# A two-layer graph attention kernel on eight cores: layer 1's second projection in halves of two batches, output norm steps on GpSimd, new orders on every engine

## The chip, the cores and the metric

The kernel runs on one Trainium2 chip, on all eight of its cores. Each core takes eight of the 64 batches and shares nothing with the others. The metric is device time in microseconds of the slowest core, as the median of several runs.

## The reference

Each batch has 128 tokens of 384 features and a 128x128 adjacency matrix of zeros and ones. Two layers of graph attention run one after the other, then a residual with a layer norm:

```
for l in range(2):
    m_left  = h @ W_left[l].T
    m_right = h @ W_right[l].T
    u_left  = h @ m_left.T  / sqrt(384)
    u_right = h @ m_right.T / sqrt(384)
    u = u_left on and above the diagonal, u_right below it      (where adj is set)
    e = exp(u) * adj
    attention = e / (sum(e, axis=2) + 1e-10)
    h_lin = h @ W_lin[l].T + b_lin[l]
    h = relu(layer_norm(attention @ h_lin, ln_a[l], ln_b[l]))   # (z - mean) / (std + 1e-3) * a + b
out = layernorm(x + h)
```

Everything is fp32.

## The kernel before

A core works on NG = 2 groups of G = 4 batches, 512 tokens in a group. There are four "steps" n: (layer 0, group 0), (layer 0, group 1), (layer 1, group 0), (layer 1, group 1). Batches are counted k = 0 to 15 over both layers, so k = 8 to 15 is layer 1, and 12 to 15 its second group, whose projection is step 3.

Every matrix product is done in three passes on numbers split into a high part (rounded to the matmul's format) and a low part (the rest): high x high, high x low, low x high. So each operand costs an operation on ScalarE that writes the high part, and one on VectorE that subtracts it from the full value and writes the low part.

The pieces of work on TensorE are these. `project(n, t)`: tile t of step n, 0 to 2 for the left and 3 to 5 for the right weights, 128 output features by 512 tokens, 3 chunks of features by 3 passes, 9 matmuls of 512 columns. `linear(k)`: h_lin of one batch, 9 matmuls of 384 columns. `scores(k)`: both sides of one batch, 9 matmuls of 256 columns. `context(k)`: attention times h_lin, 3 matmuls of 386 columns (the last two give the row's degree sum). `transpose(g, hc)`: h back to feature-major order after layer 0.

Results of project, linear and transpose go through a ring of three PSUM tiles; context has three banks, the scores two. A matmul group waits until its bank is drained (`tile_drained`), which VectorE reports with the low part or the bias addition.

Each engine runs a list written out by hand, and the lists hold the order of everything; the queues are strictly in order. ScalarE's list has `m_high` (line 572), `hlin_high` (583), the transposed h (592, 594), `exponent`, `attention_high`, `normalise` (610), `squares` (617), a table load for roots (623), `out_squares` (633), `output` (650). VectorE's has `m_low` (850), `hlin_bias` (861), `hlin_low` (868, 871), merging and gating of scores, `ln_stats`, and in layer 1 `gained` (950), `scale_offset` (957), `relu_residual` (965), `out_mean` (972), `out_variance` (986), `out_shifts` (1000), and for the last batch `out_statistics` (978, 981) and `late_output` (1006). GpSimd computes roots by a power of 0.5 (`ln_root`, 1220) and of -0.5 (`out_rstd`, 1226). Norm values are worked out per span: batches in pairs, spans 0 to 6, and batches 14 and 15 alone, spans 7 and 8.

At the start the SyncE queue sends for the first left weights, the first third of x, the first right weights, and so on; then the linear weights, bias, adjacency and the second group's x (`x1_landed`), which ScalarE and VectorE split with `second_x_high` (553) and `second_x_low` (794). TensorE warms up on 17 matmuls of a filled tile and then runs `project_first`, the step 0 projection ordered by arrival of the inputs. `bias_sum` is a row sum of the second layer's bias.

Of the kernel before, what the change touches and what calls it, by code (L numbers as in the profile page):

```python
# [4 lines left out]
F32 = mybir.dt.float32  # L5
# [11 lines left out]
HC = H // P  # L17
TOK = G * S
# [8 lines left out]
SIDES = 2  # L27
# [14 lines left out]
assert NG == 2 and L == 2 and G == 4  # L42

# [30 lines left out]
def scores_before(k):  # L74
# [6 lines left out]

TILES = [
# [5 lines left out]
    ("m", 3, 3), ("m", 3, 4), ("m", 3, 5), ("lin", 12), ("lin", 13), ("lin", 14), ("lin", 15),  # L88
# [23 lines left out]
def m_number(n, t):  # L112
    return n * SIDES * HC + t


def build(nc, x_tok, x_feat, adj_pair, w_feat, b_lin, ln_feat, gain_in, offset_in, identity_in,
          triangles_in, out):
    ctx = ExitStack()
    with ctx:
# [147 lines left out]
        out_var_done = sem("out_var_done")  # L267
# [3 lines left out]
        out_shift_done = sem("out_shift_done")  # L271
# [4 lines left out]
        root_done = sem("root_done")  # L276
        out_scale_done = sem("out_scale_done")

# [5 lines left out]
        def drained_after(engine, key):  # L284

            engine.wait_ge(tile_drained[TILE_BANK[key]], tiles_before(key) + 1)

# [45 lines left out]
        def _(pe):  # L333
# [58 lines left out]

            def linear(k):
# [22 lines left out]
            def scores(k):  # L416
# [56 lines left out]
            project(1, 0)  # L473
            linear(3)
            project(1, 1)
            context(0)
            context(1)
            project(1, 2)
            project(1, 3)
            context(2)  # L480
            project(1, 4)
            context(3)
            project(1, 5)
            linear(4)
            linear(5)
            linear(6)
            scores(4)
            transpose(0, 0)
            transpose(0, 1)
            scores(5)  # L490
            scores(6)
            transpose(0, 2)
            linear(7)
            scores(7)
            project(2, 0)
            project(2, 1)
            project(2, 2)
            context(4)
            context(5)
            project(2, 3)  # L500
            project(2, 4)
            project(2, 5)
            context(6)
            context(7)
            linear(8)
            scores(8)
            scores(9)
            linear(9)
            linear(10)
            transpose(1, 0)  # L510
            transpose(1, 1)
            scores(10)
            scores(11)
            transpose(1, 2)
            linear(11)
            context(8)
            project(3, 0)
            project(3, 1)
            context(9)
            context(10)  # L520
            project(3, 2)
            context(11)
            project(3, 3)
            project(3, 4)
            project(3, 5)
            linear(12)
            scores(12)
            scores(13)
            linear(13)
            scores(14)  # L530
            scores(15)
            context(12)
            context(13)
# [6 lines left out]
        def _(act):  # L540
            def first_weights_high(c, kind):
# [27 lines left out]
            def m_high(n, t):  # L569
                key = ("m", n, t)  # L570
                act.wait_ge(tile_full, TILE_NUMBER[key] + 1)
                nc.scalar.activation(m_hi[:, t % HC, t // HC, :], place(key)[:], ACT.Copy)\  # L572
                  .then_inc(m_hi_done, 1)
# [56 lines left out]
            def out_squares(k):  # L630
                g, b = group(k), place_in_group(k)
                act.wait_ge(mean_done, k - LAYER1 + 1)
# [14 lines left out]
            def output(k):  # L647
                g, b = group(k), place_in_group(k)
                act.wait_ge(out_shift_done, span_of(k) - FIRST_OUT_SPAN + 1)
# [3 lines left out]

            first_weights_high(0, LEFT)
            first_weights_high(0, RIGHT)
            first_weights_high(1, LEFT)
            first_weights_high(1, RIGHT)
            first_weights_high(2, LEFT)
            first_weights_high(2, RIGHT)
# [3 lines left out]
            m_high(0, 2)  # L663
# [626 lines left out]
```

## Time and profile before

| | us |
|---|---|
| median of 3 runs | 121.72 |
| the three runs | 121.40, 121.72, 122.25 |
| the profiled execution, its own time | 123.08 |
| its span on the slowest core (core 6) | 121.3 |
| spans of the other cores | 118.7 to 120.1 |
| TensorE busy in core 6 | 110.2 (91%) |
| VectorE busy | 87.8 (72%) |
| ScalarE busy | 66.5 (55%) |
| GpSimd busy | 8.6 (7%) |

Profile figures are of one execution, which was some 1.4 us longer than the median of the runs. Spans count from the first to the last instruction of a core; the execution's own time has 1.8 us around the longest. Matmuls overlap, so their durations are longer than the distance from one start to the next.

### The profile page before, as it was taken

Reading aid. Unit: us, or ns where it says so; the run is one execution under the profiler, and the core shown is the slowest. Engines: PE = TensorE matmul, PEld = TensorE weight load, DVE = VectorE, ACT = ScalarE, POOL = GpSimd, SP = SyncE. Lnnn points to the kernel's source line nnn. Section 1 sums busy time; section 2 is a strip of 40 time slices with the busy share of each in tenths; the row PEclk is TensorE's granted clock in tenths of the full one; section 3 lists DMA queues with packets and bytes.
Section 4 is the critical chain, followed back from the end, with each engine's and each line's share of the span. In section 5 each row is a group of like instructions: output and inputs, shape, how many; then the busy total and the mean of one; then the engine's idle time right before and its main releaser. Section 6 shows DMA issues by size and latency. Waiting matters only on the chain.

```text
span 121.3 us, 1701 instructions; the slowest of 8 cores (118.7 to 121.3 us)
## 1 busy us (share of the span) xinstructions
PE 110.2 (91%) x595; PEld 99.6 (82%) x595; DVE 87.8 (72%) x231; ACT 66.5 (55%) x138; POOL 8.6 (7%) x22
## 2 busy tenths in 40 slices
PE   6899999999999999999999999999999999998000
PEld 6778888999988889999888899999888899996000
DVE  1458449496957797566998773869679986999980
ACT  4144339420744433797482740597753725889890
POOL 3000000000003002000000302000022020140010
PEclk9999999999999999999999999999999999999965
DMA  3999999998000007000070000000000000300306
GB/s 88 177 285 326 327 342 257 274 186 89 12 0 3 0 5 249 10 0 3 6 253 5 0 0 0 0 0 0 5 0 0 0 3 0 130 0 0 130 13 251
DMA packets 4184, 10.40 MB, mean 86 GB/s; under 512 B 592, under 2 KB 2128, under 8 KB 4176
## 3 DMA queue, kind: packets, MB, share of 16 engines
q1 hardware_dynamic: 4176, 10.29, 30.2%
q8 instruction: 5, 0.08, 0.3%
q14 instruction: 3, 0.02, 0.1%
HBM read 8.72 MB, written 1.57 MB: 85 GB/s over the span
## 4 chain that ended last, share of the span: by engine, by line
PE 85%; DVE 5%; DMA 3%; ACT 2%; issue 1%; SPq 0%; DVEq 0%
PE tile L337 17%; PE tile L335 17%; PE tile L336 17%; PE tile L356 7%; PE c_bank L356 5%; PE u_bank L337 5%; PE u_bank L336 5%; PE u_bank L335 5%; DMA x_in<-x_feat_dram 3%; PE tile L458 2%; PE c_bank L440 2%; PE c_bank L447 2%; PE c_bank L442 2%; ACT L623 1%; DVE z L957 1%
## 5 line engine op out<-in xcount | busy, mean ns | idle before, releaser
L572 ACT ACTIVATE m_hi<-tile 128x512 fp32r<-128x512 f32 x21 | 12.5, 596 | 20.3 <-PE tile L337 17.8
L337 PE MATMUL tile<-ht_hi,w_lo 128*128 128x512 f32 x54 | 21.2, 393 | 0.0
L335 PE MATMUL tile<-ht_hi,w_hi 128*128 128x512 f32 x54 | 21.2, 392 | 0.0
L336 PE MATMUL tile<-ht_lo,w_hi 128*128 128x512 f32 x54 | 21.1, 391 | 0.0
L335 PE MATMUL tile<-w_hi,ht_hi 128*128 128x384 f32 x48 | 16.4, 341 | 0.0
L850 DVE TENSOR_TENSOR m_lo<-tile,m_hi 128x512 fp32r<-128x512 f32 x21 | 14.2, 684 | 2.9 <-ACT m_hi L572 2.6
L337 PE MATMUL tile<-w_hi,ht_lo 128*128 128x384 f32 x48 | 16.2, 337 | 0.0
L336 PE MATMUL tile<-w_lo,ht_hi 128*128 128x384 f32 x48 | 16.2, 337 | 0.0
L335 PE MATMUL u_bank<-m_hi,ht_hi 128*128 128x256 f32 x48 | 13.7, 286 | 0.0
L337 PE MATMUL u_bank<-m_hi,ht_lo 128*128 128x256 f32 x48 | 13.6, 282 | 0.0
L336 PE MATMUL u_bank<-m_lo,ht_hi 128*128 128x256 f32 x48 | 13.6, 282 | 0.0
L337 PEld LDWEIGHTS tile<-ht_hi,w_lo 128*128 128x128 f32 x54 | 10.1, 188 | 2.2
L336 PEld LDWEIGHTS tile<-ht_lo,w_hi 128*128 128x128 f32 x54 | 10.1, 188 | 1.8
L335 PEld LDWEIGHTS tile<-ht_hi,w_hi 128*128 128x128 f32 x54 | 10.2, 188 | 1.8
L861 DVE TENSOR_TENSOR hlin<-tile,bias 128x384 f32<-128x384 f32 x14 | 7.8, 555 | 4.8 <-PE tile L337 4.8
L610 ACT ACTIVATE z<-c_bank,ln_shift,ln_scale 128x384 f32<-128x384 f32 x8 | 5.1, 668 | 8.2 <-DVE ln_shift L942 8.2
L337 PEld LDWEIGHTS u_bank<-m_hi,ht_lo 128*128 128x128 f32 x48 | 9.2, 191 | 0.0
L336 PEld LDWEIGHTS u_bank<-m_lo,ht_hi 128*128 128x128 f32 x48 | 9.2, 191 | 0.0
L336 PEld LDWEIGHTS tile<-w_lo,ht_hi 128*128 128x128 f32 x48 | 9.0, 188 | 0.2
L335 PEld LDWEIGHTS u_bank<-m_hi,ht_hi 128*128 128x128 f32 x48 | 9.2, 191 | 0.0
L335 PEld LDWEIGHTS tile<-w_hi,ht_hi 128*128 128x128 f32 x48 | 9.0, 188 | 0.2
L583 ACT ACTIVATE hlin_hi<-hlin 128x384 fp32r<-128x384 f32 x14 | 7.2, 520 | 3.4 <-DVE hlin L861 3.4
(104 smaller groups left out, 216.8 us busy)
## 6 DMA issues: line engine op xcount, KB each, us to landing
residual<-x_tok_dram SPq DMA_DIRECT2D x2, 768.0 KB, 4.4
z<-w_feat_dram SPq DMA_DIRECT2D x6, 192.0 KB, 5.6
residual<-w_feat_dram SPq DMA_DIRECT2D x2, 576.0 KB, 15.1
out_dram<-residual SPq DMA_DIRECT2D x3, 384.0 KB, 2.4
adj<-adj_pair_dram SPq DMA_DIRECT2D x2, 512.0 KB, 10.9
x_in<-x_feat_dram SPq DMA_DIRECT2D x3, 256.0 KB, 5.7
x_in<-x_feat_dram SPq DMA_DIRECT2D x1, 768.0 KB, 11.4
hlin<-w_feat_dram SPq DMA_DIRECT2D x1, 576.0 KB, 8.5
```

The source lines that it names most:

```text
L335: nc.tensor.matmul(dst, lhs_hi, rhs_hi, start=first, stop=False)
L336: nc.tensor.matmul(dst, lhs_hi, rhs_lo, start=False, stop=False)
L337: return nc.tensor.matmul(dst, lhs_lo, rhs_hi, start=False, stop=last)
L356: return nc.tensor.matmul(place(("m", 0, side * HC + oc))[:], w[:, 0, side, hc, chunk(oc)], x[:, hc, :], start=hc == 0 and part == 0, stop ...
L440: nc.tensor.matmul(dst, att_hi[:, b], hlin_hi[:, b, :], start=True, stop=False)
L442: nc.tensor.matmul(dst, att_lo[:, b], hlin_hi[:, b, :], start=False, stop=False)
L447: nc.tensor.matmul(dst, att_hi[:, b], hlin_lo[:, b, :], start=False, stop=True)\
L572: nc.scalar.activation(m_hi[:, t % HC, t // HC, :], place(key)[:], ACT.Copy)\
L583: nc.scalar.activation(hlin_hi[:, b, 0:H], source, ACT.Copy).then_inc(hlin_hi_done, 1)
L610: nc.scalar.activation(z[group(k)][:, place_in_group(k), :], c_bank[k % C_BANKS][:, 0:H], ACT.Identity, bias=ln_shift[:, k:k + 1], scale=l ...
L850: nc.vector.tensor_tensor(m_lo[:, t % HC, t // HC, :], place(key)[:], m_hi[:, t % HC, t // HC, :].bitcast(F32), ALU.subtract)\
L861: nc.vector.tensor_tensor(hlin[:, place_in_group(k), :], place(key)[:, 0:H], bias[:, k // LAYER1, :], ALU.add).then_inc(tile_drained[TILE_ ...
```

## The change

Step 3's projection is no longer six tiles of one side by 512 tokens. Its tiles are ("half", h, c): output features c, both sides, and the 256 tokens of batches 2h and 2h + 1 of the group. Each takes 2 x 3 x 3 = 18 matmuls of 256 columns. Its eviction on each engine is one operation of 512 columns, as before. Scores 12 and 13 need only the three tiles of half 0, scores 14 and 15 those of half 1.

The output norm's variance and shift of spans 4, 5 and 6 move from VectorE to GpSimd, where they stand before and after the power. The mean is worked out once per span instead of once per batch (and `out_squares` waits for the span's). Shifts of spans 7 and 8 stay on VectorE.

The orders of TensorE, ScalarE and VectorE are new in most places from the first operations on. On TensorE linear 3 and 4 and contexts 0 and 1 go ahead of step 1's projection, linear 8 and 9 and contexts 4 to 6 into the first tiles of step 2's, and contexts 12 and 13 ahead of scores 14 and 15. On ScalarE the second x's first part goes ahead of the high part of tile 3 of step 0. On VectorE the first x goes ahead of the first weights' low part.

```diff
+            def project_half(h, c):
+                key, g = ("half", h, c), step_group(LAST_STEP)
+                hi, lo = ht_hi[g], ht_lo[g]
+                bank_free(key)
...
+                for side in range(SIDES):
+                    for hc in range(HC):
+                        if h == 0 and c == 0 and side == 0:
+                            drained_after(pe, ("ht", g, hc))
+                        last = passes(half_place(h, c)[:, side], w_hi[:, 1, side, hc, chunk(c)],
+                                      w_lo[:, 1, side, hc, chunk(c)], hi[:, hc, half_tokens(h)],
+                                      lo[:, hc, half_tokens(h)], hc == 0, hc == HC - 1)
+                last.then_inc(tile_full, 1)
...
-                    if first_of_group:
+                    if n == LAST_STEP and place_in_group(k) % 2 == 0:
+                        drained_after(pe, ("half", place_in_group(k) // 2, hc))
+                    elif n < LAST_STEP and first_of_group:
                         drained_after(pe, ("m", n, HC + hc))
...
+            def m_half_high(h, c):
+                key = ("half", h, c)
+                act.wait_ge(tile_full, TILE_NUMBER[key] + 1)
+                nc.scalar.activation(m_hi[:, c, :, half_tokens(h)], half_place(h, c), ACT.Copy)\
...
+            def m_half_low(h, c):
+                key = ("half", h, c)
+                dve.wait_ge(m_hi_done, m_half_number(h, c) + 1)
+                nc.vector.tensor_tensor(m_lo[:, c, :, half_tokens(h)], half_place(h, c),
+                                        m_hi[:, c, :, half_tokens(h)].bitcast(F32), ALU.subtract)\
...
+            def out_mean(s):
+                k0, k1 = SPANS[s]
+                dve.wait_ge(summed_done, k1 - LAYER1)
+                nc.vector.tensor_scalar(minus_mean[:, k0:k1], out_sum[:, k0:k1], -1.0 / H, None, ALU.mult)\
...
+            def out_variance(s):
+                pool.wait_ge(out_squares_done, k1 - LAYER1)
+                nc.gpsimd.tensor_scalar(out_var[:, k0:k1], out_square_sum[:, k0:k1], 1.0 / H, OUT_EPS,
...
+            def out_shifts(s):
+                pool.wait_ge(out_scale_done, s - FIRST_OUT_SPAN + 1)
+                nc.gpsimd.tensor_tensor(out_shift[:, k0:k1], minus_mean[:, k0:k1], out_scale[:, k0:k1], ALU.mult)\
```

TensorE's new list, from step 0's scores on (the old one is in the lines printed above):

```
scores 0-3, linear 3, linear 4, context 0, context 1, linear 5, project(1,0), project(1,1), context 2,
project(1,2), context 3, project(1,3), project(1,4), project(1,5), transpose(0,0), linear 6,
transpose(0,1), scores 4-6, transpose(0,2), scores 7, linear 7, project(2,0), project(2,1), linear 8,
context 4-6, linear 9, project(2,2), project(2,3), context 7, project(2,4), project(2,5), linear 10,
transpose(1,0), transpose(1,1), scores 8, 9, transpose(1,2), scores 10, 11, linear 11, context 8, 9,
linear 12, half(0,0), context 10, 11, half(0,1), half(0,2), linear 13, half(1,0), scores 12, 13,
half(1,1), half(1,2), context 12, 13, scores 14, 15, linear 14, linear 15, context 14, 15
```

The beginning and the end of the other lists:

```diff
 ScalarE, step 0
             m_high(0, 2)
+            second_x_high(0)
             m_high(0, 3)
             m_high(0, 4)
-            second_x_high(0)
             second_x_high(1)
             m_high(0, 5)
 VectorE, the start, and step 0
-            first_weights_low(0, LEFT)
             first_x_high(0)
+            first_weights_low(0)
             first_x_low(0)
...
             m_low(0, 4)
+            bias_sum()
+            m_low(0, 5)
```

```
ScalarE from half 1 on, new:
m_half_high(1,0), out_squares 9, 10, hlin_high 13, out_squares 11, exponent 6, output 8,
attention_high 6, output 9, m_half_high(1,1), m_half_high(1,2), squares 12, 13, output 10, 11,
exponent 7, 8, attention_high 7, 8, hlin_high 14, root_table, hlin_high 15, squares 14, ln_root 7,
out_squares 12, squares 15, out_squares 13, ln_root 8, out_squares 14, output 12, out_root 7,
output 13, out_root 8, output 14
VectorE after the low part of linear 15, new:
out_mean 6, row_eps 14, gained 14, ln_scales 7, scale_offset 14, relu_residual 14, row_eps 15,
gained 15, out_mean 7, ln_scales 8, scale_offset 15, relu_residual 15, out_statistics 15,
out_scales 7, out_shifts 7, out_scales 8, late_output 15
VectorE in step 2, new (a part):
ln_stats 4, ln_stats 5, m_low(2,1), hlin_bias 8, ln_scales 2, second_weights_low(RIGHT), hlin_bias 9,
ln_shifts 2, ln_stats 6, ln_stats 7, m_low(2,2)
```

## Rows read from the trace of the kernel before

**Rows 1.** The cores: span and granted TensorE clock.
```profile
core 5: 120.1 us, clock 0.969
core 6: 121.3 us, clock 0.978
```

**Rows 2.** Core 6 in stretches: busy us (instructions) by engine, clock, DMA share, GB/s.
```profile
60.00:110.00 50.00, 50.00 (x284) 45.96 (x283) 40.34 (x118) 30.52 (x71) 5.34 (x7) 1.00 0.07 24
110.00:121.30 11.30, 1.91 (x9) 1.11 (x7) 7.58 (x31) 7.62 (x21) 0.69 (x1) 0.76 0.28 106
```

**Rows 3.** Timeline of core 6, TensorE: start, duration in us, what, idle time before.
```profile
57.29 0.39 PE L335 MATMUL tile<-ht_hi,w_hi 128*128 128x512 f32 x1
57.52 0.39 PE L336 MATMUL tile<-ht_lo,w_hi 128*128 128x512 f32 x1
...
101.82 0.28 PE L337 MATMUL u_bank<-m_hi,ht_lo 128*128 128x256 f32 x1
101.94 0.34 PE L335 MATMUL tile<-w_hi,ht_hi 128*128 128x384 f32 x1
102.12 0.34 PE L336 MATMUL tile<-w_lo,ht_hi 128*128 128x384 f32 x1
...
111.44 0.41 PE L440 MATMUL c_bank<-hlin_hi,att_hi 128*128 128x386 f32 x1 [0.48 <-ACT hlin_hi L583]
```

**Rows 4.** Timeline of core 6, ScalarE, the tail.
```profile
109.42 1.28 ACT L623 ACT_TABLE_LOAD   x1
...
110.82 0.47 ACT L583 ACTIVATE hlin_hi<-tile 128x384 fp32r<-128x384 f32 x1
...
114.36 0.19 ACT L633 ACTIVATION_READ_ACCUMULATOR z<-residual,minus_mean 128x1 f32 x1
```

**Rows 5.** Timeline of core 6, VectorE, the tail.
```profile
111.33 0.56 DVE L871 TENSOR_TENSOR hlin_lo<-tile,hlin_hi 128x384 fp32r<-128x384 f32 x1 [0.23 <-ACT hlin_hi L583]
...
112.66 0.54 DVE L965 SCALAR_TENSOR_TENSOR residual<-z,residual 128x384 f32<-128x384 f32 x1
...
115.32 0.62 DVE L957 SCALAR_TENSOR_TENSOR z<-z,ln_scale,offset 128x384 f32<-128x384 f32 x1
...
115.97 0.56 DVE L965 SCALAR_TENSOR_TENSOR residual<-z,residual 128x384 f32<-128x384 f32 x1
...
116.56 0.56 DVE L978 BATCH_NORM_STATS2 out_stats<-residual 128x6 f32<-128x384 f32 x1
...
117.90 0.48 DVE L1006 TENSOR_SCALAR residual<-residual,out_moments,out_scale 128x384 f32<-128x384 f32 x1
```

**Rows 6.** Groups of core 6 by shape: count, busy us, mean ns, idle before.
```profile
L335 PEld LDWEIGHTS tile<-ht_hi,w_hi 128*128 128x128 f32 x54 | 10.2, 188 | 1.8
...
L799 DVE TENSOR_TENSOR w_lo<-residual,w_hi 128x1152 fp32r<-128x1152 f32 x2 | 2.7, 1350 | 0.0
```

**Rows 7.** Timeline of core 6, GpSimd, and VectorE beside its first power.
```profile
0.73 0.10 POOL L1229 MEMSET half<- 128x2 f32 x1 [0.29 <-POOLq L1274]
...
37.48 0.91 POOL L1220 TENSOR_TENSOR root<-moments,half 128x2 f32<-128x2 f32 x1 [35.90 <-DVE moments L923]
...
107.61 0.69 POOL L1220 TENSOR_TENSOR root<-square_sum,half 128x2 f32<-128x2 f32 x1 [0.85 <-ACT z L617]
...
37.32 0.53 DVE L868 TENSOR_TENSOR hlin_lo<-hlin,hlin_hi 128x384 fp32r<-128x384 f32 x1
```

**Rows 8.** Timeline of core 1, VectorE and TensorE, the start.
```profile
4.90 0.42 DVE L774 CAST ht_hi<-x_in 128x512 fp32r<-128x512 f32 x1
...
5.38 0.50 PE L356 MATMUL tile<-ht_hi,w_hi 128*128 128x512 f32 x1 [0.51 <-DVE ht_hi L774]
```

**Rows 9.** The second x: ScalarE of core 1, ScalarE and TensorE of core 5.
```profile
19.52 1.15 ACT L553 ACTIVATE ht_hi<-x_in 128x512 fp32r<-128x512 f32 x2 [1.49 <-DMA x_in<-x_feat_dram]
...
22.01 1.15 ACT L553 ACTIVATE ht_hi<-x_in 128x512 fp32r<-128x512 f32 x2 [3.50 <-DMA x_in<-x_feat_dram]
...
24.43 0.39 PE L335 MATMUL u_bank<-m_hi,ht_hi 128*128 128x256 f32 x1 [0.47 <-DVE m_lo L850]
```

More of the change, by code:

```diff
@@ L17 @@
 HC = H // P
+LAST_STEP = 3
 TOK = G * S
@@ L42 @@
 assert NG == 2 and L == 2 and G == 4
+FIRST_WEIGHTS = [(c, k) for c in range(HC) for k in (LEFT, RIGHT)]
 def group(k):
@@ L286, in drained_after, with half_tokens, half_place @@
             engine.wait_ge(tile_drained[TILE_BANK[key]], tiles_before(key) + 1)
+        def half_tokens(h):
+            return slice(h * 2 * S, (h + 1) * 2 * S)
+        def half_place(h, c):
+            return place(("half", h, c))[:].rearrange("p (side s) -> p side s", side=SIDES)
         def score_place(k):
@@ L492, in _ @@
             transpose(0, 2)
+            scores(7)
             linear(7)
-            scores(7)
             project(2, 0)
             project(2, 1)
-            project(2, 2)
+            linear(8)
             context(4)
             context(5)
+            context(6)
+            linear(9)
+            project(2, 2)
             project(2, 3)
+            context(7)
             project(2, 4)
             project(2, 5)
[L503 to L508, printed above, removed]
             linear(10)
@@ L511, in _ @@
             transpose(1, 1)
+            scores(8)
+            scores(9)
+            transpose(1, 2)
             scores(10)
             scores(11)
-            transpose(1, 2)
             linear(11)
             context(8)
-            project(3, 0)
-            project(3, 1)
             context(9)
+            linear(12)
+            project_half(0, 0)
             context(10)
-            project(3, 2)
             context(11)
[L523 to L526, printed above, removed]
+            project_half(0, 1)
+            project_half(0, 2)
+            linear(13)
+            project_half(1, 0)
             scores(12)
             scores(13)
-            linear(13)
+            project_half(1, 1)
+            project_half(1, 2)
+            context(12)
+            context(13)
             scores(14)
             scores(15)
-            context(12)
-            context(13)
             linear(14)
@@ L757, in _ @@
             ln_root(7)
-            output(11)
+            out_squares(12)
             squares(15)
-            out_squares(12)
+            out_squares(13)
             ln_root(8)
-            out_squares(13)
             out_squares(14)
+            output(12)
             out_root(7)
-            output(12)
             output(13)
@@ new lines, in _ @@
+            hlin_bias(11)
+            hlin_bias(12)
+            attention_low(5)
+            row_eps(9)
+            hlin_low(11)
+            gained(9)
+            m_half_low(0, 0)
+            row_eps(10)
+            ln_scales(4)
+            row_eps(11)
+            scale_offset(8)
+            scale_offset(9)
+            relu_residual(8)
+            ln_scales(5)
+            gained(10)
+            m_half_low(0, 1)
+            scale_offset(10)
+            m_half_low(0, 2)
+            relu_residual(9)
```

408 lines of the change are left out of this document (196 added, 212 removed), and 7 rows, old and new, of the table TILES.

## The prediction

> **What bounds the kernel now.** I read the page first, then the cores, the busy time in stretches, the timelines of TensorE, ScalarE, VectorE and GpSimd, and last the start of each core. The cores come first because the time is that of the slowest: core 6 has 121.3 us, core 5 has 120.1 [rows 1], the other six lie between 118.7 and 119.3. The reader should see in the stretches that TensorE is busy for 50.00 of 50 us from 60 to 110, at the full granted clock (its 2.4 GHz level), and for only 1.91 us of the last 11.3 [rows 2]. From the first real matmul to the last projection no pause stands in core 6's timeline. So nothing that ScalarE, VectorE or GpSimd save in the middle can bring time; only three places can: the start, the number and length of the matmuls, and the tail after TensorE.
>
> The length of a matmul is read from the distance between two starts, not from its own duration, as they overlap. With 512 columns it is 57.52 - 57.29 = 0.23 us (0.229 over nine), with 256 columns 101.94 - 101.82 = 0.12 us (0.119 over nine), with 384 columns 102.12 - 101.94 = 0.18 (0.175 over nine) [rows 3].
>
> The tail is a relay: the last projection is followed by the copy of it on ScalarE (110.82), which has stood behind a table load of 1.28 us (109.42) [rows 4]; then its low part on VectorE (111.33), the last context (111.44, after 0.48 us of idle TensorE), its squares on ScalarE, and then six microseconds in which VectorE works nearly without a gap until the last output starts at 117.90 [rows 3 to 5]. The store ends the span 2.9 us after that output's end.
>
> **The change part by part.**
> (a) *Halves.* A projection tile of 9 matmuls of 512 columns becomes one of 18 of 256 columns, six times. 18 x 0.119 - 9 x 0.229 = 0.08 us, times 6 = +0.5 us, all on the path, since TensorE has no pause. The shape of the new matmuls is that of the scores, which the trace shows, so the price is nearly certain. The evictions stay six of 512 columns on either engine. I take the two-sided destination at the same price.
>
> (b) *TensorE's order.* A permutation costs nothing unless a wait is not met. I walked the new lists of all three engines with the steps of the trace (from start to start, less than the durations, as neighbours overlap: VectorE 0.60 us for a low part, 0.47 for 384 columns, 0.34 for 256; ScalarE 0.49, 0.41, 0.31). Context 0 comes 2.5 us earlier, at 32.3; its low attention is done at 31.2. Thin places are in the third projection step. The work ahead of its first tile is the same set as before, so it begins at 57.29 again [rows 3]. Then 2 tiles, linear 8, contexts 4 to 6 and linear 9 put the third tile at 57.29 + 4.12 + 3.14 + 1.59 = 66.1, where its bank is drained at 65.9; the fourth at 68.2 wants the low part of the right weights, which VectorE starts after the root of span 2, at 66.6, and which takes 1.35 us [rows 6]: 67.95. Both are met by some 0.2 us. The last halves are drained at 105.5, wanted at 105.8. With an error of 0.2 us in each such place I put 0 to 0.6 us on stalls, and take 0.1. Scores 14 and 15 now end 1.1 us closer to their contexts, but these still come 3.5 us after: the low part of attention 7 is done at 109.7 and wanted at 110.9.
>
> (c) *Tail.* Two contexts (1.06 us) move ahead of the last scores, so the norms of batches 12 and 13 start earlier. TensorE ends the last projection 0.5 later than now. The table load moves only 0.2 us: ScalarE now has attention 8 ahead of the copy of batch 14. So the last copy starts at 111.0 (now 110.82), its low part at 111.5 (now 111.33). From there the sum of batch 13 (0.54 us, at 112.66 today), one mean, a variance and a shift leave the list [rows 5]. I counted the rest: 112.0 mean, row term, gain product (0.06, 0.07, 0.47), two small steps with a wait (0.47), offset to sum 0.65 (as 115.32 to 115.97), sum 0.48; row term, product, mean and small steps again (0.07, 0.47, 0.06, 0.48), so that the last offset starts at 115.28 (now 115.32), the sum at 115.93 (115.97), the statistics at 116.52 (116.56), the output at 117.86 (117.90) [rows 5]. Four fewer operations win little, as the waits of one operation for the one before lie open in their place. In other words, the end stays where it is: the tail gives back the 0.5 us of (a). Error 0.4 either way.
>
> (d) *Norm operations on GpSimd.* Three variances and three shifts leave VectorE. No such operation on GpSimd is in the trace. Its fill takes 0.10 us, its power of the same two columns 0.69, in one case 0.91 [rows 7]. I take 0.3 us, nearer to the fill, as it is the power that is heavy. In the last use the chain variance, power, shift then takes 0.1 + 0.3 + 0.7 + 0.3 + waits 0.1 = 1.5 us after the squares of batch 13. These now end at 114.55 [rows 4]; out_squares(13) will end near 114.05, as the ScalarE list has it. The output of batch 12 can then start at 115.55, while ScalarE is busy with the squares of batch 14 to 115.6 anyway: hidden. With 0.69 to 0.91 each the chain ends at 116.3 to 116.8, two outputs of 0.60 and a root behind it, so the last root starts at 117.8 to 118.3 instead of 117.4: + 0.4 to 0.9 us. With 0.10 it costs nothing. It can't gain, as ScalarE is the later one. The GpSimd part for span 4 stands ahead of attention 6 on ScalarE (output(8) is queued before it, TensorE's context 12 waits for that); the chain may last 3 us there before context 12 at 104.2 feels it.
>
> The 0.91 us case began at 37.48, while VectorE had run a subtraction of two SBUF tensors since 37.32; the one of 107.61 took 0.69 [rows 7]. The Trainium skill, "GPSIMD Engine Reference", Specifications, says that GpSimd shares its SBUF interfaces with VectorE and contends with VectorE instructions that have two SBUF inputs. The trace agrees with it here (0.22 us). It speaks against this change, since three operations in a row are exposed instead of one; by it the chain of the tail would be up to 0.4 us longer, still near ScalarE's own 115.6. The same page, section Instruction dispatch, gives about 6 us for the first call of a freshly loaded kernel; the first power here shows nothing of the kind.
>
> (e) *The start.* VectorE converts x before the low part of the first weights. In core 1 x was converted right behind that low part, at 4.90, with no wait of its own, and TensorE idled 0.51 us until 5.38 [rows 8]. x had landed earlier, so up to 0.5 us is won in such a core. In core 6 x landed at 5.2, after that low part: nothing. As the slowest core counts, I take 0, and keep -0.4 for the range.
>
> (f) *The second x.* ScalarE now converts its first part ahead of the fourth tile of step 0; today after the fifth. The DMA of it is what decides: in core 1 ScalarE already idled 1.49 us for it (19.52), in core 5 3.50 us (22.01), and there TensorE stood 0.47 us before the third part of scores 0, for the last low part of step 0 [rows 9]. In the new order that core would have: conversion 22.01, tiles 3 and 4 copied by 23.1 and 23.6, second conversion, tile 5 copied 24.03 to 24.62, its low part after the bias sum (0.46) 24.82 to 25.5, so the matmul of 24.43 starts at 25.6: +1.15 us in a core whose x lands late. In core 1 the same chain ends 3.5 us after landing, at 23.05, wanted at 23.3: covered. In core 6 covered also (x was there before 20.18).
>
> Sum for the profiled execution (123.08 us, its span 121.3 and 1.8 around): + 0.5 (a) + 0.1 (b) - 0.5 (c: it starts 0.5 late and ends in place) + 0 (d) + 0 (e) + 0 (f, core 6) = + 0.1; with half of the thin places missed + 0.3. I take + 0.3: 123.4. The median of the runs, 121.72, lies 1.36 below the profiled one, whose core 6 got its first real matmuls late and slowly; the same sum on it gives 122.0.
>
> **The rivals.**
> *A core whose second x lands late becomes the slowest.* For it: one core of eight had it, and it was the second slowest, 120.1 us. On 121.72 a typical slowest span is 119.9, so such a core may well be the one that counts. It decides as soon as x lands more than some 0.3 us later than in core 1. Price 1.15 + 0.1 to 0.3: 123.1 us. Against it: where a core begins as core 6 does here, that still covers it (120.1 + 1.3 = 121.4 beside 121.5).
> *GpSimd is dear.* At 0.7 to 0.9 us an operation the tail is 0.4 to 0.9 longer: 122.6. If only a first use were dear, above 3 us, context 12 would wait.
> *The start and the tail both give.* -0.4 for x, nothing missed, the tail 0.3 better than I count: 0.5 - 0.5 - 0.4 - 0.3 = -0.7, 121.0 us. More isn't to be had: the relay behind the last copy is a chain of dependent steps.
> *The halves are dearer than scores.* Weights are loaded twice as often, 188 ns each [rows 6]; at 256 columns the scores show that they hide. If they didn't, 108 matmuls at 0.188 instead of 0.119 would be + 7.5 us; no row of 256 columns shows it.
>
> **How the numbers follow.** Forecast (tail gives the halves back) 0.50, 121.4 to 122.7; late x 0.26, 122.7 to 123.9; dear GpSimd 0.10, 122.2 to 123.3; start and tail 0.13, 120.6 to 121.4; dear halves 0.01. 1% is 1.2 us, about what a measurement of this kernel can tell from no change (its three runs spread over 0.85 us): below 120.5 or above 122.9. Faster by over 1%: about 0.06, from the last third of the third rival and the spread. Slower: 0.8 of late x, 0.3 of GpSimd, 0.01 of halves and 0.05 of the forecast's upper end: 0.29. Range 120.9 to 123.7.
>
> **What would show it.** (a) starts of the half matmuls 0.12 us apart, six tiles in 12.9 us instead of 12.4. (b) TensorE still at 50.00 of 50 us, no idle entry from 20 us on. (c) the last projection of TensorE ends 0.5 later against the first linear tile, the last output of VectorE keeps its place. (d) variance and shift rows of GpSimd, and output(12) behind ScalarE's own work, not behind GpSimd. (e) TensorE's first matmul nearer to the warm-up's end. (f) ScalarE idle for x ahead of the fourth tile, and TensorE idle at scores 0 in the core where x is latest. Wrong I would be if the stalls at (b) add up in a row, or if the tail is bound by a step that I counted as hidden.

## The result, and the profile after

| | before | after |
|---|---|---|
| median of 11 runs each, us | 121.88 | 122.90 |
| lowest to highest | 121.40 to 122.43 | 121.78 to 123.58 |
| ratio of the times | | 1.0071, 95% interval 1.0046 to 1.0096 |
| the profiled execution | 123.08 (span 121.3, core 6) | 122.33 (span 120.6, core 5) |
| mean span of single cores | 119.50 +- 0.06 (77 cores, in later runs of this kernel) | 119.97 +- 0.08 (the 88 cores of these runs) |
| of them above 120.5 us | 3% | 26% |

The change made the kernel 0.7% slower, some 0.9 us. That is within the 1% that counts as no difference, and inside the range. But it is not the time of the forecast's main case (121.4 to 122.7). It lies in the case of the late second x (122.7 to 123.9).

In many later runs one die had a lower granted clock, so the comparisons below use the spans of single cores, and only of those whose mean clock was above 0.95. +- is one standard error.

The last two rows of the table say where to look. The mean core lost 0.47 us, the slowest core 0.9 (before's spans are of other runs than its times, which makes the first figure the looser one). A kernel whose cores are above 120.5 in 26% of cases has such a core among eight in nearly every run (if independent, 1 - 0.74^8 = 91%), and 10 of the 11 runs had one; with 3% it is one run in five. So I read two things: what every core pays, and what a few pay.

The cores of the profiled execution, and core 6 in the stretches of [rows 2] (the last one 1.3 us shorter):

```profile
core 0: 119.1 us, clock 0.978
...
core 5: 120.6 us, clock 0.970
core 6: 120.0 us, clock 0.971
core 7: 120.1 us, clock 0.979
```
```profile
60.00:110.00 50.00, 49.91 (x336) 48.02 (x334) 38.57 (x108) 30.02 (x69) 5.69 (x11) 1.00 0.09 33
110.00:120.00 10.00, 0.94 (x3) 0.48 (x3) 6.17 (x22) 5.67 (x18) 1.16 (x3) 0.65 0.20 79
```

TensorE is as full as before from 60 to 110 (the 0.09 us is the gap ahead of the last context); a pause, if there is one, is earlier.

*What every core pays.* I call a core clean if it counts by its clock and TensorE stood nowhere in step 0. TensorE takes the same time in all clean cores. From the start of the first linear tile (core 6: 20.18 before, 18.52 after) I count the time to the landmarks of the tail. The rows of before are in [rows 3 to 5]; after, in core 6, these are the starts on TensorE, ScalarE, VectorE and GpSimd, in that order:

```profile
18.52 0.41 PE L352 MATMUL tile<-w_hi,ht_hi 128*128 128x384 f32 x1
...
102.17 0.28 PE L352 MATMUL tile<-ht_hi,w_hi 128*128 128x256 f32 x1
102.29 0.28 PE L353 MATMUL tile<-ht_lo,w_hi 128*128 128x256 f32 x1
...
107.32 0.34 PE L354 MATMUL tile<-w_hi,ht_lo 128*128 128x384 f32 x1
...
110.24 0.41 PE L475 MATMUL c_bank<-hlin_hi,att_hi 128*128 128x386 f32 x1 [0.33 <-ACT hlin_hi L625]
```
```profile
107.51 0.31 ACT L647 ACTIVATE att_hi<-delta 128x128 fp32r<-128x128 f32 x1 [0.42 <-DVE delta L952]
107.73 0.47 ACT L625 ACTIVATE hlin_hi<-tile 128x384 fp32r<-128x384 f32 x1
108.22 1.28 ACT L665 ACT_TABLE_LOAD   x1
...
109.62 0.47 ACT L625 ACTIVATE hlin_hi<-tile 128x384 fp32r<-128x384 f32 x1
...
114.13 0.69 ACT L695 ACTIVATE residual<-residual,out_shift,out_scale 128x384 f32<-128x384 f32 x1
```
```profile
106.66 0.61 DVE L1010 SCALAR_TENSOR_TENSOR z<-z,ln_scale,offset 128x384 f32<-128x384 f32 x1
107.19 0.29 DVE L952 TENSOR_TENSOR delta<-expd,adj 128x128 f32<-128x128 f32 x1
...
116.44 0.48 DVE L1052 TENSOR_SCALAR residual<-residual,out_moments,out_scale 128x384 f32<-128x384 f32 x1
```
```profile
112.66 0.27 POOL L1263 TENSOR_SCALAR out_var<-out_square_sum 128x2 f32<-128x2 f32 x1 [7.52 <-ACT z L675]
113.01 0.69 POOL L1269 TENSOR_TENSOR out_scale<-out_var,minus_half 128x2 f32<-128x2 f32 x1
113.78 0.20 POOL L1275 TENSOR_TENSOR out_shift<-minus_mean,out_scale 128x2 f32<-128x2 f32 x1
```

| us after the first linear tile, core 6 | before | after | forecast |
|---|---|---|---|
| last matmul of batch 14's linear tile | 88.16 | 88.80 (+0.64) | +0.5 |
| copy of that tile on ScalarE | 88.54 | 89.21 (+0.67) | |
| table load of ScalarE | 89.24 | 89.70 | +0.2 |
| copy of the last projection | 90.64 | 91.10 (+0.46) | +0.18 |
| last context | 91.26 | 91.72 (+0.46) | |
| last output | 97.72 | 97.92 (+0.20) | -0.04 |

The half matmuls start 0.12 us apart. The last copy and the last context come 0.46 later, and the relay behind the copy is 0.26 shorter (6.82 instead of 7.08). So each clean core pays 0.20.

*What a few pay.* Core 5, the slowest, took 99.39 us for the same stretch, core 7 98.68; the other six 97.84 to 97.95. TensorE, ScalarE and VectorE of core 5, where ScalarE's first line and VectorE's first line each wait for a transfer:

```profile
19.40 0.34 PE L354 MATMUL tile<-w_hi,ht_lo 128*128 128x384 f32 x1
20.51 0.45 PE L352 MATMUL tile<-w_hi,ht_hi 128*128 128x384 f32 x1 [0.77 <-DVE m_lo L896]
20.79 0.34 PE L353 MATMUL tile<-w_lo,ht_hi 128*128 128x384 f32 x1
...
24.33 0.28 PE L354 MATMUL u_bank<-m_hi,ht_lo 128*128 128x256 f32 x1
24.73 0.39 PE L352 MATMUL u_bank<-m_hi,ht_hi 128*128 128x256 f32 x1
```
```profile
21.18 0.64 ACT L589 ACTIVATE ht_hi<-x_in 128x512 fp32r<-128x512 f32 x1 [4.43 <-DMA x_in<-x_feat_dram]
21.72 1.07 ACT L608 ACTIVATE m_hi<-c_bank 128x512 fp32r<-128x512 f32 x2
22.67 0.63 ACT L589 ACTIVATE ht_hi<-x_in 128x512 fp32r<-128x512 f32 x1
23.19 0.60 ACT L608 ACTIVATE m_hi<-c_bank 128x512 fp32r<-128x512 f32 x1
```
```profile
19.14 0.74 DVE L889 COPY_PREDICATED adj<-triangles,adj 128x512 f32<-128x512 uint32 x1 [1.38 <-DMA adj<-adj_pair_dram]
19.78 1.27 DVE L896 TENSOR_TENSOR m_lo<-tile,m_hi 128x512 fp32r<-128x512 f32 x2
```

The second linear tile waits for its bank, drained by `m_low(0, 1)`. In the new order that stands behind `gates(0)`, which waits for the adjacency; before, the gate stood behind the last tile's low part. The distance 19.40 to 20.51 is 1.11 where 0.175 is normal: 0.93 lost, of which the idle entry shows 0.77, as matmuls overlap. The next distance is 0.28 (+0.10). Later, 24.33 to 24.73 loses 0.28 and the one behind it 0.10 again; this one is x's chain. Together 1.4 of the 1.48 us, 1.03 of it at the stall by the gate. Lesson for reading: the loss of a stall is the distance of starts, not the idle entry.

### The profile page after: what moved, and what is told of

It is laid out like the page before. It is cut to its first block, busy times and chain, and to the rows that moved or that the text cites. A ratio compares the mean times of both kernels' runs of the same rounds, so it can differ in the third digit from the quotient of the medians.

```text
span 120.6 us, 1806 instructions; the slowest of 8 cores (119.1 to 120.6 us)
## 1 busy us (share of the span) xinstructions
PE 109.2 (91%) x649; PEld 100.2 (83%) x649; DVE 86.7 (72%) x222; ACT 66.3 (55%) x138; POOL 9.4 (8%) x28
## 4 chain that ended last, share of the span: by engine, by line
PE 68%; DMA 11%; DVE 7%; SPq 5%; ACT 3%; issue 2%; DVEq 0%
PE tile L353 15%; PE tile L352 15%; PE tile L354 15%; DMA x_in<-x_feat_dram 11%; PE u_bank L352 5%; PE u_bank L354 5%; PE u_bank L353 5%; PE tile L493 2%; PE c_bank L475 2%; PE c_bank L482 2%; PE c_bank L477 2%; DVE m_lo L896 2%; DVE z L1010 1%; SPq L321 1%; ACT L665 1%
## 5 line engine op out<-in xcount | busy, mean ns | idle before, releaser
L353 PE MATMUL tile<-ht_lo,w_hi 128*128 128x512 f32 (+1 forms) x72 | 24.3, 338 | 0.0
L354 PE MATMUL tile<-ht_hi,w_lo 128*128 128x512 f32 (+1 forms) x72 | 24.3, 337 | 0.0
L352 PE MATMUL tile<-ht_hi,w_hi 128*128 128x512 f32 (+1 forms) x72 | 24.3, 337 | 0.0
L354 PEld LDWEIGHTS tile<-ht_hi,w_lo 128*128 128x128 f32 x72 | 13.5, 188 | 1.5
L352 PEld LDWEIGHTS tile<-ht_hi,w_hi 128*128 128x128 f32 x72 | 13.5, 188 | 1.3
L353 PEld LDWEIGHTS tile<-ht_lo,w_hi 128*128 128x128 f32 x72 | 13.5, 188 | 1.3
L896 DVE TENSOR_TENSOR m_lo<-tile,m_hi 128x512 fp32r<-128x512 f32 x15 | 10.1, 681 | 6.0 <-ACT m_hi L608 5.8
L608 ACT ACTIVATE m_hi<-tile 128x512 fp32r<-128x512 f32 x15 | 8.7, 596 | 7.4 <-PE tile L354 7.2
L354 PEld LDWEIGHTS tile<-w_hi,ht_lo 128*128 128x128 f32 x48 | 9.0, 187 | 0.0
L921 DVE TENSOR_TENSOR hlin_lo<-hlin,hlin_hi 128x384 fp32r<-128x384 f32 x14 | 7.7, 551 | 1.6 <-ACT hlin_hi L625 1.6
```

What stands on the lines that cost most here:

```text
L352: nc.tensor.matmul(dst, lhs_hi, rhs_hi, start=first, stop=False)
L353: nc.tensor.matmul(dst, lhs_hi, rhs_lo, start=False, stop=False)
L354: return nc.tensor.matmul(dst, lhs_lo, rhs_hi, start=False, stop=last)
L896: nc.vector.tensor_tensor(m_lo[:, t % HC, t // HC, :], place(key)[:], m_hi[:, t % HC, t // HC, :].bitcast(F32), ALU.subtract)\
L921: nc.vector.tensor_tensor(hlin_lo[:, b, 0:H], hlin[:, b, :], hlin_hi[:, b, 0:H].bitcast(F32), ALU.subtract).then_inc(hlin_lo_done, 1)
```

## The experiments

| kernel | core spans | mean | above 120.5 | first linear tile to last output, clean cores | ratio to before |
|---|---|---|---|---|---|
| before, beside e0 to e3 | 77 | 119.50 +- 0.06 | 3% | 97.69 to 97.78 | |
| before, beside e4 to e7 | 224 | 119.47 +- 0.03 | 3% | | |
| before, beside e8 to e11 | 192 | 119.43 +- 0.04 | 4% | | |
| the change | 88 | 119.97 +- 0.08 | 26% | 97.84 to 97.95 | 1.0071 [1.0046, 1.0096] |
| e0_before | 34 | 119.70 +- 0.11 | 9% | 97.68 to 97.79 | none |
| e1_x_back | 30 | 119.90 +- 0.12 | 10% | 97.88 to 97.97 | none |
| e2_gates_back | 32 | 120.13 +- 0.12 | 34% | 97.93 to 97.94 | none |
| e3_both | 72 | 119.47 +- 0.07 | 7% | 97.86 to 97.95 | none |
| e4_before_x_last | 100 | 119.33 +- 0.05 | 2% | 97.69 to 97.78 | 1.0028 [0.9973, 1.0083] |
| e5_halves_alone | 70 | 119.99 +- 0.06 | 7% | 98.21 to 98.35 | 1.0029 [0.9980, 1.0077] |
| e6_norm_on_vector | 84 | 119.82 +- 0.06 | 4% | 97.97 to 98.05 | 1.0031 [0.9980, 1.0083] |
| e7_both_again | 96 | 119.46 +- 0.04 | 2% | 97.89 to 97.95 | 0.9969 [0.9929, 1.0009] |
| e8_old_start | 100 | 119.59 +- 0.05 | 4% | 97.84 to 97.97 | 0.9950 [0.9905, 0.9995] |
| e9_norm_on_gpsimd | 42 | 120.83 +- 0.05 | 79% | 99.02 to 99.14 | 1.0116 [1.0052, 1.0180] |
| e10_and_x_first | 88 | 120.83 +- 0.07 | 68% | 99.00 to 99.15 | 1.0114 [1.0054, 1.0174] |
| e11_x_last_again | 94 | 119.33 +- 0.05 | 4% | 97.68 to 97.77 | 0.9967 [0.9916, 1.0018] |

The ratios are of whole executions ("none": too few of them). Their slowest core is often one that began late (121.6 to 121.8 in before and in the others alike), so for differences of 0.2 us the means say more. Noise in the means is not only counting: e0_before is the kernel before, and its 119.70 and 9% stand beside 119.50 and 3% of the same kernel.

The share above 120.5 mixes two kinds of core, those that began late and those that were stalled. In eight profiled cores (core 6 of before is one) the first linear tile started at 19.9 to 20.5 us instead of some 18. There the first x was converted at 5.20 to 5.34 us, TensorE idled 0.50 to 0.64 us ahead of its first real matmul, and the next 8 to 11 matmuls of 512 columns followed each other at 0.43 us instead of 0.23. That is the pace of the 1.2 GHz level (512 columns in 0.43 us are 1.2 a ns), though the granted clock in the rows of core 6 reads 1.00 there. Core 6 of before, where three take 1.28 us, and core 1, which idled as long (0.51) and where three take 0.69:

```profile
7.15 1.48 PE L356 MATMUL tile<-ht_hi,w_lo 128*128 128x512 f32 x3
8.43 1.48 PE L356 MATMUL tile<-ht_lo,w_hi 128*128 128x512 f32 x3
```
```profile
6.18 0.85 PE L356 MATMUL tile<-ht_hi,w_lo 128*128 128x512 f32 x3
6.87 0.85 PE L356 MATMUL tile<-ht_lo,w_hi 128*128 128x512 f32 x3
```

These late starts are in five of the kernels, before and changed ones, and cost some 2 us. What sets them off is not shown.

The stretch from the first linear tile to the last output repeats to 0.1 us and leaves the start out: the sharpest measure for what every core pays.

**Which wait costs the late cores?** All of e1 to e3 are the changed kernel with other places in step 0.

e0_before: the kernel before, unchanged.

> The kernel before once more, unchanged, for the spans of all eight cores in many runs. Theory 1 (the loss sits in cores whose DMAs land late in step 0): the eight spans are narrow, most of 118.7 to 119.5 us, and the slowest core lies about 120.0; few above 120.5. Theory 2 (the halves' own +0.5 us is the loss, in every core): its typical (median) core is 0.5 to 0.8 us below that of the changed kernel, whose eleven runs show a median core of about 119.9. Ratio 1.000.

A late second x is nothing rare in it: two of the six cores that count. Core 3 got x at 21.77 and stood 0.52 us at scores 0, core 7 at 22.12 and stood 0.77; their stretches are 98.50 and 98.81 instead of 97.7 to 97.8.

e1_x_back: ScalarE converts x behind the copies of tiles 3 and 4 again.

```diff
             m_high(0, 2)
-            second_x_high(0)
             m_high(0, 3)
             m_high(0, 4)
+            second_x_high(0)
             second_x_high(1)
             m_high(0, 5)
```

> The changed kernel with one thing undone on ScalarE: the second x is converted after tiles 3 and 4 of step 0 again, not ahead of tile 3. Theory 1, with x as the main cause: 122.3 us, ratio to before 1.003, TensorE's idle before scores 0 in late cores at most 0.5 us. Theory 1b (the adjacency gate on VectorE is the cause, not x): still 122.8, 1.007. Theory 2 (halves): still 122.8, 1.007.

e2_gates_back: the gate goes back behind the last low part, x stays in its new place.

```diff
             first_linear_low()
-            gates(0)
             m_low(0, 1)
...
             m_low(0, 4)
+            m_low(0, 5)
+            gates(0)
             bias_sum()
-            m_low(0, 5)
```

So the last low part also goes ahead of the bias sum.

> The changed kernel with one thing moved on VectorE: the gate of the first adjacency, which waits for a DMA, goes behind the last low part of step 0; the order of x on ScalarE stays that of the change. Theory 1: the idle of 0.77 us before linear 1 that one core had is gone, the one before scores 0 stays or grows; 122.6 us, ratio 1.005. Theory 1b: 122.2, ratio 1.002. Theory 2: 122.8, 1.007.

e3_both: VectorE as in e2, and all three copies of tiles 3 to 5 ahead of x.

> The changed kernel with both waits on late DMAs taken off the path of step 0: the second x converted only after all six tiles of step 0 on ScalarE, the adjacency gate behind the last low part on VectorE. Theory 1: no idle of TensorE after its first matmul in any core but for the last context, 122.0 us, ratio 1.001 (the halves' +0.5 less the shorter tail). Theory 2: 122.6 or more, ratio 1.005 or more.

e2 and e3 ran side by side and differ only in ScalarE's order around x. e2 keeps the loss (120.13, 34% above 120.5), e3 is level with before (119.47, 7%). So x's place costs most of it: 0.66 +- 0.15 us in the mean. Moving the gate alone, as e2 does, gives nothing that can be seen, as x's chain then costs nearly the same: core 0 got x at 21.20, and TensorE shows two idle entries:

```profile
21.20 0.63 ACT L589 ACTIVATE ht_hi<-x_in 128x512 fp32r<-128x512 f32 x1 [4.69 <-DMA x_in<-x_feat_dram]
```
```profile
23.10 0.39 PE L352 MATMUL u_bank<-m_hi,ht_hi 128*128 128x256 f32 x1 [0.40 <-DVE m_lo L896]
...
24.59 0.39 PE L352 MATMUL u_bank<-m_hi,ht_hi 128*128 128x256 f32 x1 [0.28 <-DVE m_lo L896]
```

What the gate is worth beside x stays open. e1 keeps it ahead and puts x back: its mean, 119.90, is not below the change's (119.97) and 0.43 +- 0.14 above e3's, though only 10% of its cores are above 120.5. The traces show no cause for that in step 0: none of e1's six profiled cores that count has a stall, and the two above 120.5 (cores 3 and 5) are late starts, 19.96 and 20.05. In the 14 profiled cores of the change and of e1 the gate waited for its transfer in four (0.55 to 1.38 us) and stalled TensorE in one.

The profiled cores give the price of a landing. "x after" is the start of its conversion after the first linear tile, "lost" the stretch up to TensorE's last matmul over that of the same kernel's clean cores (in core 5 of after 1.03 of the 1.5 went at the gate):

| kernel, core | x after | lost |
|---|---|---|
| before, core 5 | 3.60 | 0.7 |
| e0_before, core 3; core 7 | 3.69; 4.00 | 0.8; 1.1 |
| after, core 2 | 1.79 | 0 |
| after, core 7; core 5 | 2.57; 3.27 | 0.8; 1.5 |
| e2_gates_back, core 4; core 0 | 2.99; 3.43 | 1.0; 1.5 |
| e7_both_again, core 2; core 7 | 2.81; 4.19 | 0; 0 |
| e11_x_last_again, core 6; core 5 | 3.55; 4.35 | 0; 0 |

The change moved the point from which x costs time by about 1 us: 2.57 costs now what 3.69 did. With the copies ahead of x a landing 4.19 us after costs nothing. ScalarE of core 7 of e7_both_again, and TensorE at scores 0, where the change stalls:

```profile
16.64 1.97 ACT L608 ACTIVATE m_hi<-c_bank 128x512 fp32r<-128x512 f32 x3
22.01 1.68 ACT L589 ACTIVATE ht_hi<-x_in 128x512 fp32r<-128x512 f32 x3 [3.40 <-DMA x_in<-x_feat_dram]
```
```profile
24.16 0.28 PE L354 MATMUL u_bank<-m_hi,ht_lo 128*128 128x256 f32 x1
24.29 0.28 PE L352 MATMUL u_bank<-m_hi,ht_hi 128*128 128x256 f32 x1
```

**What do the parts cost without these waits?**

e4_before_x_last: the kernel before, with tile 5 ahead of x on both engines.

```diff
 ScalarE
+            m_high(0, 5)
             second_x_high(0)
             second_x_high(1)
-            m_high(0, 5)
 VectorE
             m_low(0, 4)
+            m_low(0, 5)
             hlin_bias(0)
             hlin_bias(1)
             second_x_low(0)
-            m_low(0, 5)
```

> The kernel before with the last tile of step 0 (high part on ScalarE, low part on VectorE) ahead of everything that waits for the second x. Theory 1 (a late x reaches TensorE through the tiles queued behind it): the idle before scores 0, up to 0.77 us in late cores of the kernel before, is gone; typical core 119.5 us as before, fewer cores above 120.0; slowest core 0.1 to 0.3 us shorter, ratio 0.998. Theory 2 says nothing here: 1.000.

e5_halves_alone: before, with `project_half`, `m_half_high` and `m_half_low` in the places of the six tiles of step 3. All else as before.

> The kernel before with step 3's six tiles as halves, two batches and both sides each, in the same places of all orders; nothing else. Both theories give the price of the halves by the sum: 108 matmuls of 256 columns for 54 of 512, +0.5 us in every core, as the tail keeps its length: typical core 120.0 for 119.5, ratio 1.004. If the halves hid their cost, 1.000; if they were dearer than scores, 1.01 or more.

e6_norm_on_vector: e3_both, with variance and shift of spans 4 to 6 on VectorE again, those of span 6 in the places that the old list gave them. The mean stays once per span.

> The changed kernel with both waits taken off (as e3_both), and the three variances and three shifts of the output norm back on VectorE, placed where VectorE is free before the last copies, and the last ones as in the kernel before. Theory of the prediction (GpSimd's part is hidden): within 0.2 us of e3_both, typical core 119.3 to 119.5. If GpSimd's chain had held the tail: 0.3 us or more shorter. If taking them off VectorE was what shortened the tail: 0.1 to 0.3 longer (two operations of 0.07 in the last stretch).

e7_both_again: e3_both once more.

> The changed kernel with both waits on late DMAs off the path of step 0, as e3_both, once more beside the others of this call. Theory 1: typical core 119.3 to 119.6, equal to the kernel before within 0.2 us, ratio 0.998 to 1.002. Theory 2: 0.5 us more than before, 1.004.

The halves cost 0.54 us in the stretch and 0.52 in the mean. The new orders of the middle and the tail, with the norm steps, give 0.3 of it back (98.25 to 97.93). Of that 0.12 is the norm steps' (TensorE's last matmul to the last output: 5.96 in e5, 5.82 in e6, 5.70 in e7). The means of e6 and e7 differ by 0.36, more than their stretches; in e6's profile two cores had their first linear tile at 20.2 and 20.5, late starts of the kind above, and the means don't settle the rest. e4 has no stalled core, but gains only 0.14 us in the mean.

**The start, and a version better than both?**

e8_old_start: e7_both_again with VectorE's first two operations exchanged.

```diff
-            first_x_high(0)
             first_weights_low(0)
+            first_x_high(0)
```

> The changed kernel with step 0's waits removed (as in e3_both and e7_both_again) and, at the start, VectorE's old order: the low part of the first weights ahead of the first x. In clean cores e7_both_again needed 97.93 us from its first linear tile to the last output, before 97.72, and yet the cores of the two have the same mean span (119.46 and 119.47). So 0.2 us must come from ahead of the first linear tile. Theory 1, x first is worth 0.2 us on average (though the prediction took it at nothing): the mean span of the cores rises to 119.65. Theory 2, the difference of the means is chance, or the start is set by when x lands: 119.45, as e7_both_again. Either way the part from the first linear tile on stays at 97.93.

The mean is 0.13 above e7 (0.16 above its own before, where e7 was level with its before), the stretch the same. This points to some 0.15 us for x first, with an error of 0.07. By the slowest cores e8 looks better than before, by the mean worse: at this size the ratio of the few whole executions decides nothing.

e9_norm_on_gpsimd: e4_before_x_last with the change's norm steps (mean once per span; variance and shift on GpSimd) in the old orders.

```diff
 VectorE
-            out_mean(12)
...
-            out_mean(13)
+            out_mean(6)
...
-            out_variance(6)
...
-            out_shifts(6)
 GpSimd
+            out_variance(6)
             out_rstd(6)
+            out_shifts(6)
```

> The kernel before, with the last tile of step 0 ahead of the second x on ScalarE and VectorE (e4_before_x_last) and with the change's norm steps: variance and shift of spans 4 to 6 on GpSimd, the mean once per span. No halves, and the orders of before. Theory 1, what these steps save depends on VectorE's last relay, where e6_norm_on_vector lost 0.12 us against e7_both_again: the stretch from TensorE's last matmul to the last output falls from 5.96 to 5.82 to 5.87, the mean span of the cores from 119.33 to about 119.2. Theory 2, the mean of span 6 comes later than the mean of batch 12 alone did, so ScalarE starts its squares 0.7 us later and everything behind it moves: no gain, 5.96 or more.

e10_and_x_first: e9 with x first on VectorE.

> e9_norm_on_gpsimd and, besides, the first x ahead of the first weights' low part on VectorE, as in the change. This is the candidate that should beat both kernels: every part of the change that saves time, without the halves and without its waits in step 0. If x first is worth 0.2 us, the mean span of the cores is 0.2 below e9_norm_on_gpsimd, about 119.0, and 0.5 below the kernel before; if not, equal to e9_norm_on_gpsimd.

Both are 1.1% slower than before: the second theory for e9, and by much more than either gave. The stretch is 1.3 us longer, 1.09 of it in the tail (7.05); the rest is ahead of TensorE's last matmul, where ScalarE waited 0.57 us for the mean of span 5. ScalarE, GpSimd and VectorE of core 6 of e9:

```profile
112.56 0.62 ACT L634 ACTIVATE z<-residual,minus_mean 128x384 f32<-128x384 f32 x1 [0.72 <-DVE minus_mean L977]
...
116.03 1.31 ACT L654 ACTIVATE residual<-residual,out_shift,out_scale 128x384 f32<-128x384 f32 x2 [1.14 <-POOL out_shift L1219]
117.25 0.28 ACT L645 ACTIVATE out_var<-out_moments,out_eps 128x1 f32<-128x1 f32 x1
```
```profile
114.05 0.58 POOL L1213 TENSOR_SCALAR out_var<-out_square_sum 128x2 f32<-128x2 f32 x1 [6.97 <-ACT z L634]
114.72 1.01 POOL L1225 TENSOR_TENSOR out_scale<-out_var,minus_half 128x2 f32<-128x2 f32 x1
115.80 0.20 POOL L1219 TENSOR_TENSOR out_shift<-minus_mean,out_scale 128x2 f32<-128x2 f32 x1
```
```profile
113.97 0.62 DVE L961 SCALAR_TENSOR_TENSOR z<-z,ln_scale,offset 128x384 f32<-128x384 f32 x1
114.62 0.56 DVE L969 SCALAR_TENSOR_TENSOR residual<-z,residual 128x384 f32<-128x384 f32 x1
...
117.56 0.16 DVE L991 RECIPROCAL out_scale<-out_var 128x1 f32<-128x1 f32 x1 [1.53 <-ACT out_var L645]
```

It reads backwards: the last output waits for ScalarE's root, this stands behind outputs 12 and 13, these wait 1.14 us for GpSimd's shift, and GpSimd began late because ScalarE's squares of batch 12 had waited 0.72 us for a mean that now comes after batch 13. GpSimd's chain is longer too: from the end of the squares of batch 13 to output 12 it is 2.06 us (113.97 to 116.03), 1.49 in before (114.55 to 116.04). So by the trace both parts cost, some 0.6 for GpSimd's and most of the rest for the mean; no run has one of them alone. In the change both are hidden, since contexts 12 and 13 are earlier and output 12 stands behind the squares of batch 14 (114.13, with no idle before it). e10 is equal to e9 (120.83 both), so x first doesn't show there; its worth stays unsettled between 0 and 0.2.

e11_x_last_again: e4 once more.

> e4_before_x_last once more, to be compared with the two kernels above on the same chip. Theory 1: removing the stall of late cores lowers the mean span of the cores of before by 0.1 to 0.15 us and the share above 120.5 us from 3% to 1 or 2%, as at its first run (119.33). Rival: it was chance, and the mean is that of before, 119.47. From the first linear tile to the last output it needs 97.7 in every core, with no idle TensorE at scores 0.

0.10 below its own before, after 0.14 the first time: together 0.12 +- 0.05. It is the one version that was below before twice, with no stall in any profiled core, but as a time of the slowest core no gain is shown (0.9967, interval to 1.0018; 1.0028 the first time).

## Why the prediction missed its main case

Point by point, by its steps.

- *(a) Halves, +0.5.* Right: 0.12 us a step, 0.54 measured by itself, and no pause for the doubled weight loads. The rival of dear halves is out.
- *(b) TensorE's order, 0 to 0.6, took 0.1.* Right: 0.64 less the 0.54 of the halves. There is no idle entry from 25 us to the last context in any core. The thin places in steps 2 and 3 held.
- *(c) The tail keeps its place.* Missed by 0.24. The relay behind the copy was counted right (6.82, forecast 117.86 - 111.0 = 6.86). What failed is "the table load moves only 0.2 us": it moved 0.46. Two terms were too small. TensorE was 0.64 later and not 0.5: 0.54 are the halves, and the rest is the 0.1 of (b), which the sum has but this step has not. And having attention 8's weights ahead of the copy of batch 14 saves 0.21 us between that copy and the load (0.49 instead of 0.70), not 0.3. In both kernels this copy starts as soon as TensorE has the tile; before, core 6, on TensorE and ScalarE:

```profile
108.34 0.34 PE L337 MATMUL tile<-w_hi,ht_lo 128*128 128x384 f32 x1
...
108.72 0.49 ACT L583 ACTIVATE hlin_hi<-tile 128x384 fp32r<-128x384 f32 x1 [0.19 <-PE tile L337]
109.11 0.30 ACT L605 ACTIVATE att_hi<-delta 128x128 fp32r<-128x128 f32 x1
```

  After, ScalarE also waited 0.42 us for the gated weights of attention 8 (107.51), which on VectorE stand behind the scale of batch 12 (106.66, 107.19 above). That looks like the cause and is not: without it ScalarE would have waited for the tile, whose last matmul ran from 107.32 to 107.66, and the copy began at 107.73. For a clean core the whole sum gives +0.1, and measured is +0.20.
- *(d) GpSimd hidden, 0.3 an operation.* Right: 0.19 to 0.27, the power 0.69, output 12 behind ScalarE's own work. "It can't gain" was too strong: 0.12 us by e6 against e7, VectorE's share. And the rival's mechanism is real: with the old orders (e9) GpSimd's chain reaches the last output and, with the later mean, costs 1.1 us in the tail.
- *(e) The start, 0.* At most 0.2 us better; not settled.
- *(f) The late second x.* The mechanism and its price were right: +1.15 forecast for the landing of core 5 of before [rows 9]. In the new order a landing at 3.27 loses 1.5 with the gate, in e2 one at 3.43 loses 1.5 without it; at 3.60 it would lose some 1.7 to 1.8, if each later moment counts in full, 1.0 to 1.1 more than the 0.7 of before. The landing that counts was right too: "more than some 0.3 us later than in core 1" is 1.9 after the first linear tile, and 1.79 loses nothing, 2.57 loses 0.8. The step that failed is the weight given to it: the sum takes "0 (f, core 6)", and the main case, with 0.50, has no late core in it. One core of eight in one profile was taken for an exception, and its landing for the measure. But the landing from which the new order stalls is 1 us earlier, and more cores reach it. After, 2 of 8 profiled cores were in it, and 26% of cores over the runs were above 120.5, so nearly every execution has one. That 122.90 lies inside the range is owed to this rival, not to the sum that gave 122.0.
- *Not foreseen:* the gate ahead of `m_low(0, 1)`. The list was in the change, and the profile of before shows no wait for the adjacency, since the gate stood some 6 us later. It makes the first stall of core 5 (0.93 us), but in e2, without it, the late core loses as much.

The sum as measured, mean core: +0.54 halves, -0.34 middle, tail and norm steps, 0 to -0.2 start, +0.5 waits in step 0 (119.97 against 119.46 of e7) = +0.5 to +0.7; measured +0.47. The +0.5 is itself the difference of two measured means, so this sum is no proof by itself; in the profile after, the stalls are 1.5 and 0.8 us in two cores, 0.3 in the mean of eight. The slowest core makes 0.9 of it.

## What to carry to other kernels

When the time is that of the slowest of several cores, ask of each wait for a transfer in which share of the cores it bites: an execution escapes it only if all cores do (0.74^8 = 9% here). Moving one such wait ahead by 1 us costs more than its mean. In a strict queue nothing that waits for a late transfer should stand ahead of an operation that frees a buffer for the bound engine. Small operations moved to a side engine are free only in the order that hides them: variance and shift on GpSimd gave 0.12 us in the new order, and in the old one, together with the later mean, cost 1.1.

## What the runs showed of the hardware

- The same transfer lands at very different times. The conversion of the second x (768 KB) began at 18.69 us in core 3 of the profile after and at 21.18 in core 5, in both with ScalarE idle for it; in e7_both_again at 18.86 or earlier in core 3 and at 22.01 in core 7. All cores run the same program.
- A stalled TensorE pays once more behind the stall: the first matmul's distance to the next was 0.28 instead of 0.175 us (384 columns) and 0.22 instead of 0.119 (256 columns), with the granted clock at 1.00 from 20 to 24 us in that core. The same distances stand behind transposes with no stall (0.26 at 54.55 us and 0.20 at 51.97 in core 6 of before).
- GpSimd's variance of 128x2 took 0.19 us by itself and 0.58 where it began beside VectorE's scale of two SBUF tensors, its power 0.69 and 1.01 (e9, core 6). The Trainium skill, "GPSIMD Engine Reference", Specifications, says that GpSimd contends with such VectorE instructions for their shared SBUF interface; these rows agree, with 0.39 and 0.32 us an operation, more than the 0.22 that the prediction had read in the rows of before.
- What counts is which of the two began first. The power took 0.91 to 1.01 us in all 210 cases of the profiled cores in which a VectorE operation of two SBUF tensors was already running at its start, and 0.69 in all 354 in which one began during it. One of the latter, e9, core 6:

```profile
104.55 0.69 POOL L1225 TENSOR_TENSOR out_scale<-out_var,minus_half 128x2 f32<-128x2 f32 x1
```
```profile
104.64 0.56 DVE L872 TENSOR_TENSOR hlin_lo<-hlin,hlin_hi 128x384 fp32r<-128x384 f32 x1 [0.39 <-ACT hlin_hi L584]
```
